# Expert down product in three passes over rounded halves, with W2 split block by block

**Profiler page.** How to read it: one execution, slowest core, us unless ns; L and a number is a source line. 1 busy time by engine, 2 the same in 40 slices (tenths; PEclk the granted TensorE clock), 3 DMA queues, 4 the chain that set the end, 5 groups by cost and what they waited for, 6 DMA issues and landing times.

```text
span 705.6 us, 13199 instructions
## 1 busy us (share of the span) xinstructions
PE 659.5 (93%) x4657; PEld 576.9 (82%) x4657; DVE 262.7 (37%) x608; ACT 306.3 (43%) x1046; POOL 232.0 (33%) x254
## 2 busy tenths in 40 slices
PE   1799899999999999899999989999999999999993
PEld 1577697769777976689899989999999999999992
DVE  3457627872786276563732311111111111111110
ACT  2377525662566258445443533333342333334240
POOL 3075313531352136255477103121221212122221
PEclk9999999999999999899999999999999999999998
DMA  9192100010000100130085226767776767775730
GB/s 287 23 292 52 48 2 1 2 48 1 1 1 1 60 1 21 41 120 1 9 317 190 85 69 182 225 203 220 207 216 192 233 182 246 226 207 160 195 100 1
DMA packets 48491, 82.35 MB, mean 117 GB/s; under 512 B 6220, under 2 KB 35692, under 8 KB 48300
## 3 DMA queue, kind: packets, MB, share of 16 engines
q10 hardware_dynamic: 15392, 42.70, 18.8%
q1 hardware_dynamic: 25788, 30.00, 13.5%
q0 software_dynamic: 7248, 8.81, 7.0%
HBM read 65.56 MB, written 16.84 MB: 117 GB/s over the span
## 4 chain that ended last, share of the span: by engine, by line
PE 81%; DVE 10%; ACT 4%; issue 2%; DMA 1%; POOL 1%; DVEq 0%; ACTq 0%; POOLq 0%
PE bank_s L1131 20%; PE bank_m L1145 19%; PE bank_s L955 4%; PE bank_o L983 4%; ACT pr L770 3%; PE bank_m L209 2%; PE bank_m L211 2%; PE bank_m L210 2%; DVE pT L498 2%; PE bank_t L967 2%; PE bank_s L950 2%; PE bank_q L209 2%; PE bank_t L209 2%; PE bank_q L210 2%; PE bank_q L211 2%
## 5 line engine op out<-in xcount | busy, mean ns | idle before, releaser
L867 ACT ACTIVATE hbT<-bank_s,b_col 128x128 f32<-128x128 f32 x312 | 89.0, 368 | 179.2 <-PE bank_s L1131 166.0
L1145 PE MATMUL bank_m<-we,hbT 128*128 x624 | 141.3, 380 | 0.9 <-DVE yb L718 0.9
L1145 PEld LDWEIGHTS bank_m<-we,hbT 128*128 128x128 f32 x624 | 115.7, 190 | 15.2 <-issue 1.2
L331 POOL TENSOR_TENSOR pr<-pr,rsum 128x480 f32<-128x480 f32 x64 | 63.7, 995 | 153.1 <-DVE rsum L491 153.1
L770 ACT ACTIVATE pr<-bank_s,nmax 128x120 f32<-128x120 f32 x256 | 88.2, 371 | 50.7 <-DVE nmax L487 50.7
L718 DVE TENSOR_TENSOR yb<-bank_m,b_bc 128x256 f32<-128x256 f32 x39 | 16.6, 425 | 222.5 <-PE bank_m L1145 222.5
L419 POOL TENSOR_TENSOR nop<-nop 128x1 f32<-128x1 f32 x39 | 7.1, 183 | 231.3 <-DVE yw L723 231.3
L1131 PEld LDWEIGHTS bank_s<-xsT,w1b 128*128 128x128 f32 x608 | 70.8, 192 | 2.5 <-issue 1.5
L1131 PE MATMUL bank_s<-xsT,w1b 128*128 128x128 f32 x608 | 71.0, 275 | 1.3 <-ACT xsT L873 1.3
L420 POOL DMA_INDIRECT out_dram<-yw,xs x39 | 61.0, 1563 | 6.4 <-POOL nop L419 6.3
L770 ACT ACTIVATION_READ_ACCUMULATOR pr<-bank_s,nmax 128x1 f32 x256 | 55.6, 217 | 0.0
(11 more groups left out here) (234 smaller groups left out, 1321.4 us busy)
## 6 DMA issues: line engine op xcount, KB each, us to landing
w1b<-in_L_ffn_W ACTq DMA_DIRECT2D x18, 1024.0 KB, 5.3
wq_raw<-in_L_ffn_W ACTq DMA_DIRECT2D x9, 1024.0 KB, 5.8
wo_raw<-in_L_ffn_W ACTq DMA_DIRECT2D x9, 1024.0 KB, 5.8
we<-in_L_ffn_W SPq DMA_DIRECT2D x8, 1024.0 KB, 6.6
slots<-padrow SPq DMA_DIRECT2D x1, 5167.5 KB, 24.2
xs<-slots ACTq DMA_DIRECT2D x36, 132.5 KB, 2.4
xg<-in_x SPq DMA_DIRECT2D x4, 512.0 KB, 4.3
out_dram<-xall SPq DMA_DIRECT2D x4, 512.0 KB
```

The lines of the kernel that those rows point to most:

```text
L331: nc.gpsimd.tensor_tensor(pt, pt, rsum[:, n % 2, h, :].rearrange("p (t a) -> p t a", a=1).broadcast_to([P, GT, SK]), ALU.mult).then_inc(s[ ...
L867: last = nc.scalar.activation(hbT[:, i % 2, f, :], bank_h[h][:, c * P:(c + 1) * P], ACT.Silu, bias=b1_col[:, i % 2, f:f + 1])
L1145: last = nc.tensor.matmul(bank_y[:, 0:C], hbT[:, i % 2, f, :], we2[:, bass.ds(slot, 1), f, :].rearrange("p a c -> p (a c)"), start=f == 0, ...
```

**Starting point.**

| | before |
|---|---|
| time, median of 3 (lowest to highest) | 706.71 us (704.34 to 707.02) |
| profiled execution: its time / its span | 707.37 / 705.6 us |
| mean granted TensorE clock | 0.984 |
| busy: TensorE, VectorE, ScalarE, GpSimd | 93%, 37%, 43%, 33% of the span |
| down product, L1145: instructions, busy | 624, 141.3 us |
| idle before L1145 | 0.9 us |
| DMA share, 500 to 600 us | 0.74, 214 GB/s |

**Reference program.**

```python
def _moe_forward(x3, Wg, W1, b1, W2, b2, Ws1, bs1, Ws2, bs2):   # E = 8, top 2, H = 256, F = 1024
    x = x3.reshape(-1, h)                                       # 8 * 256 tokens
    probs = jax.nn.softmax(x @ Wg, axis=-1)
    vals, idx = jax.lax.top_k(probs, 2)
    weights = vals / (jnp.sum(vals, axis=-1, keepdims=True) + 1e-9)
    cw = jnp.zeros((T, E)).at[jnp.arange(T)[:, None], idx].set(weights)
    act = jax.nn.silu(jnp.einsum('th,ehf->tef', x, W1) + b1)
    y = jnp.einsum('tef,efh->teh', act, W2) + b2                # the product that is changed
    out = jnp.einsum('te,teh->th', cw, y)
    return out + 0.1 * (jax.nn.silu(x @ Ws1 + bs1) @ Ws2 + bs2)
```

**Patch.** The hidden activations and W2 are split into rounded halves, and the down product runs as three passes with them. ScalarE writes hh_hi in two copies per block, behind each four SiLUs; VectorE subtracts to get hh_lo. For each block GpSimd copies the whole W2 of its expert (128 x 2048) to w2_hi and VectorE subtracts to get w2_lo; these lie in aT_hi and aT_lo, which the shared expert has left, in two halves by the parity of the block. hh_hi and hh_lo take over the space of xrows. The wait on we_ready moves from TensorE to GpSimd, and the load of an expert's W2 waits for the splits rather than for the down product.

```diff
--- before.py
+++ after.py
@@ -63,7 +63,13 @@
         ident = sb("ident", [P, P], F32)
         identb = sb("identb", [P, P], BF16)
         xall = sb("xall", [P, TILES, C], F32)
-        xrows = sb("xrows", [P, TILES, ROW], F32)
+
+        r = ExitStack()
+        xrows = sb("xrows", [P, TILES, ROW], F32, r)
+        r.close()
+        hh_hi = sb("hh_hi", [P, 2, NF, P], F32R)
+        hh_lo = sb("hh_lo", [P, 2, NF, P], F32R)
+        _xr = sb("xrows_rest", [P, TILES * ROW - 4 * NF * P], F32)
 
 
         w = ExitStack()
@@ -171,7 +177,7 @@
                    ln1 xbo xt ct xt_hi xt_lo ct_hi ct_lo vp v_act v_dve mb qk_q qk_k q_s k_s
                    sc mx ex rc nrm tp pt pv a_hi a_lo wo_d x2 ln2 dv_st dv_ag dv_rs
                    ztp z_hi z_lo lgt lgc xb2 ws1_in ws2_in ws1_hi ws1_lo ws2_hi ws2_lo hp silu h_hi h_lo_pool h_lo_dve yp ysum outst
-                   rexp rdve rpre scat placed ebready b2in we_in we_ready xsT_p xsT_c g1 b1_c hsilu g2 yadd yw_s added nopped""".split()
+                   rexp rdve rpre scat placed ebready b2in we_in we_ready xsT_p xsT_c g1 b1_c hsilu hh_hi_s hh_lo_s w2_hi_s w2_lo_s g2 yadd yw_s added nopped""".split()
         s = {n: sem(n) for n in names}
         wraw_in = [sem(f"wraw_in{i}") for i in range(6)]
         w1_in = [sem(f"w1_in{i}") for i in range(U)]
@@ -194,6 +200,7 @@
         cols = lambda t, n: t[:, :].rearrange("p (k n) -> p k n", n=n)
         w1_home = [t[:, :].rearrange("p (k f) -> p k f", k=KC) for t in (wq_raw, w1b1, wo_raw, w1b3)]
         hT_hi, hT_lo = aT_hi, aT_lo
+        w2_hi, w2_lo = (v[:, :, :].rearrange("p a n -> p (a n)").rearrange("p (r f c) -> p r f c", r=2, f=NF) for v in (aT_hi, aT_lo))
         sh = xg[:, :, :].rearrange("p t c -> p (t c)").rearrange("p (r n) -> p r n", r=2)
         bqk = bias_t[:, 0:3 * PAIRS].rearrange("p (i a) -> p i a", i=3)
         bs1c = bias_t[:, 3 * PAIRS:3 * PAIRS + NF]
@@ -288,7 +295,7 @@
                 store(3)
                 for e in range(2, NE):
 
-                    sp.wait_ge(s["g2"], 1 + sp.value_load(startsi[0:1, e - 1:e], min_val=0, max_val=NBLK))
+                    sp.wait_ge(s["w2_lo_s"], 1 + sp.value_load(startsi[0:1, e - 1:e], min_val=0, max_val=NBLK))
                     load_expert(e)
                     sp.wait_ge(s["we_in"], 16 * (e + 1))
                     sp.sem_inc(s["we_ready"], 1)
@@ -409,8 +416,23 @@
 
                 nc.gpsimd.memset(nop[:, :], 0.0).then_inc(s["nopped"], 1)
                 last_token = pool.to_reg(B * S - 1)
+
+                def split_w2(i):
+                    e = pool.value_load(ebi[0:1, 0, i:i + 1], min_val=0, max_val=NE - 1)
+                    slot = pool.value_load(ebi[0:1, 1, i:i + 1], min_val=0, max_val=1)
+                    pool.wait_ge(s["we_ready"], e + 1)
+                    nc.gpsimd.tensor_copy(w2_hi[:, i % 2, :, :], we2[:, bass.ds(slot, 1), :, :].rearrange("p a f c -> p (a f) c")).then_inc(s["w2_hi_s"], 1)
+                pool.wait_ge(s["ebready"], 1)
+                pool.wait_ge(s["yp"], G * GT)
+                pool.wait_ge(s["we_in"], 32)
+                pool.sem_inc(s["we_ready"], 2)
+                split_w2(0)
+                split_w2(1)
                 pool.wait_ge(s["outst"], 16 * G)
                 for i in range(NBLK):
+                    if i + 2 < NBLK:
+                        pool.wait_ge(s["g2"], i + 1)
+                        split_w2(i + 2)
                     pool.wait_ge(s["yw_s"], i + 1)
                     if i:
                         pool.wait_ge(s["added"], 16 * i)
@@ -708,11 +730,30 @@
                 def bias(i):
                     e = dve.value_load(ebi[0:1, 0, i:i + 1], min_val=0, max_val=NE - 1)
                     nc.vector.tensor_copy(b1_col[:, i % 2, :], b1_all[:, bass.ds(e, 1), :].rearrange("p a f -> p (a f)")).then_inc(s["b1_c"], 1)
+
+                def split_w2(i):
+                    slot = dve.value_load(ebi[0:1, 1, i:i + 1], min_val=0, max_val=1)
+                    dve.wait_ge(s["w2_hi_s"], i + 1)
+                    nc.vector.tensor_tensor(w2_lo[:, i % 2, :, :], we2[:, bass.ds(slot, 1), :, :].rearrange("p a f c -> p (a f) c"),
+                                            w2_hi[:, i % 2, :, :].bitcast(F32), ALU.subtract).then_inc(s["w2_lo_s"], 1)
+
+                def inner_lo(i):
+                    for h in range(2):
+                        q = slice(h * NF // 2, (h + 1) * NF // 2)
+                        dve.wait_ge(s["hh_hi_s"], 2 * i + h + 1)
+                        nc.vector.tensor_tensor(hh_lo[:, i % 2, q, :], hbT[:, i % 2, q, :], hh_hi[:, i % 2, q, :].bitcast(F32),
+                                                ALU.subtract).then_inc(s["hh_lo_s"], 1)
+                dve.sem_inc(s["w2_lo_s"], 1)
                 dve.wait_ge(s["ebready"], 1)
                 bias(0)
                 bias(1)
+                split_w2(0)
+                inner_lo(0)
+                split_w2(1)
                 dve.wait_ge(s["b2in"], 16)
                 for i in range(NBLK):
+                    if i + 1 < NBLK:
+                        inner_lo(i + 1)
                     e = dve.value_load(ebi[0:1, 0, i:i + 1], min_val=0, max_val=NE - 1)
                     dve.wait_ge(s["g2"], i + 1)
                     nc.vector.tensor_tensor(yb[:, i % 2, :], bank_y[:, 0:C], b2_bc[:, bass.ds(e, 1), :].rearrange("p a c -> p (a c)"),
@@ -724,8 +765,8 @@
                                             ALU.mult).then_inc(s["yw_s"], 1)
                     if i + 2 < NBLK:
 
-                        dve.wait_ge(s["hsilu"], 2 * (i + 1))
                         bias(i + 2)
+                        split_w2(i + 2)
 
             @block.scalar
             def _(act):
@@ -867,6 +908,9 @@
                             last = nc.scalar.activation(hbT[:, i % 2, f, :], bank_h[h][:, c * P:(c + 1) * P], ACT.Silu,
                                                         bias=b1_col[:, i % 2, f:f + 1])
                         last.then_inc(s["hsilu"], 1)
+                        act.wait_ge(s["hsilu"], 2 * i + h + 1)
+                        q = slice(h * NF // 2, (h + 1) * NF // 2)
+                        nc.scalar.activation(hh_hi[:, i % 2, q, :], hbT[:, i % 2, q, :], ACT.Copy).then_inc(s["hh_hi_s"], 1)
 
                 def rows_t(i):
                     act.wait_ge(s["xsT_p"], i + 1)
@@ -1106,7 +1150,6 @@
                         down(n // NF)
 
                 pe.wait_ge(s["ebready"], 1)
-                pe.sem_inc(s["we_ready"], 2)
 
                 def rows_t(i):
 
@@ -1133,17 +1176,13 @@
                         last.then_inc(s["g1"], 1)
 
                 def expert_down(i):
-                    e = pe.value_load(ebi[0:1, 0, i:i + 1], min_val=0, max_val=NE - 1)
-                    slot = pe.value_load(ebi[0:1, 1, i:i + 1], min_val=0, max_val=1)
-                    pe.wait_ge(s["hsilu"], 2 * (i + 1))
-                    if i == 0:
-                        pe.wait_ge(s["we_in"], 32)
-                    pe.wait_ge(s["we_ready"], e + 1)
+                    pe.wait_ge(s["hh_lo_s"], 2 * (i + 1))
+                    pe.wait_ge(s["w2_lo_s"], i + 2)
                     if i:
                         pe.wait_ge(s["yadd"], i)
                     for f in range(NF):
-                        last = nc.tensor.matmul(bank_y[:, 0:C], hbT[:, i % 2, f, :], we2[:, bass.ds(slot, 1), f, :].rearrange("p a c -> p (a c)"),
-                                                start=f == 0, stop=f == NF - 1)
+                        last = three(bank_y[:, 0:C], lambda lo: (hh_lo if lo else hh_hi)[:, i % 2, f, :],
+                                     lambda lo: (w2_lo if lo else w2_hi)[:, i % 2, f, :], f == 0, f == NF - 1)
                     last.then_inc(s["g2"], 1)
                 rows_t(0)
                 expert_up(0)
```

**Effect.** The edit cost 0.99% of the run time.

The changed kernel takes 712.24 us (median of 10), the kernel before 705.18 us beside it: a ratio of 1.0099, with a 95% interval of 1.0076 to 1.0123. It is 1% slower where 3% faster was forecast.

The account below looks back on a forecast made before the run. TensorE was taken to bound the expert stage, 7.25 us per block over 39 blocks, 283 of 706 us. At 6.65 us per block 23.4 us are saved, about 2 us lost at the start: 685 us, range 677 to 700.

Parts of the forecast that it names:

- The passes save 0.74 us per block on TensorE: Expert stage's down product: 24 passes take 2.88 us instead of 3.62; 0.6 us per block kept, 23.4 us in all.
- The price of a pass: Down product in the expert stage: passes of 256 columns start 0.12 us apart, as in the shared expert's down product.
- ScalarE's chain: From an up product's start, SiLUs, two rounding copies and xsT copy end near 6.6 us, against 6.51 us of TensorE work.
- VectorE has room: VectorE per block: 0.42 + 0.35 + 0.21 us now, plus 1.4 us for lower halves and at most 2.8 us for W2.
- GpSimd is the doubtful one: GpSimd per block: W2 copy bounded at 4.8 us, near 7 us with DMA issue and waits; would leave about 698 us.
- The way to end slower: GpSimd's W2 copy over 6 us beside VectorE's subtraction; block 8 us, kernel about 735 us; slower by over 0.5%: chance 0.09.
- 2 us lost at the start: Start of the expert stage: xsT of block 1 comes behind two new copies, losing about 2 us of the gain.

**Why the prediction was wrong.**

The main cause: the SiLUs came to wait for a tiny VectorE copy that stands still, or stands behind yw which does, while GpSimd casts W2. (In VectorE's turn for a block come the lower halves, which are the subtractions for hh_lo; yb, the down product with its bias; yw, yb times the routing weight; the bias copy; and the subtraction for w2_lo.) With that copy (eight bias columns per block) moved from behind yw to the head of VectorE's turn, and nothing else changed, the kernel took 689.09 us instead of 712.24, against 706.08 before; the SiLUs' waits for it fell from 119.5 to 15.6 us. Some 5 of these 23 us are another effect, told below. With the cast cut to eight columns and the order kept, the kernel took 692.3 us. The rival was the output's indirect DMA, which lands late and holds up GpSimd. With that DMA left out the bias copy still held the SiLUs in nearly all blocks, and up products were still 7.19 us apart (7.38 in the changed kernel); with the cast cut, it still landed a median 5.5 us after its issue, and most blocks took 6.6 us.

- *The passes save 0.74 us per block on TensorE; 0.6 us of it are kept.* The saving was right, the keeping was not: a block of the changed kernel took 7.38 us in the mean. Its undisturbed up products are 6.6 to 6.8 us apart, 7.25 before, and with the passes alone and no splitting the kernel took 681.69 us against 705.77, 24 us less. The price of a pass, 0.12 us from the shared expert, held.
- *ScalarE's chain, with its two rounding copies, ends at 6.6 us and limits the block.* Mis-sized. With the bias copied earlier it ends 5.85 us after the start of the up product (517.85 to 523.70, the end of xsT), since a wait on ScalarE's own result costs 0.02 us and not the 0.15 assumed. TensorE limits there.
- *VectorE has room.* This is the step that failed. Durations were added up, and a wait of the SiLUs for VectorE was put at nothing: 0.42 + 0.35 + 0.21 us now, 1.4 for lower halves, at most 2.8 for W2. Their sum was about right, with W2 at 2.29 us. But yw and the bias copy do not keep their durations beside a busy GpSimd. In the changed kernel the bias copy lasts 0.16 to 0.26 us outside the cast and up to 2.07 in it, yw 0.35 and up to 2.5; each that starts during a cast ends within 0.2 us of that cast's end. And the sum never asked who waits for the smallest item: the SiLUs of the block after next. From yb to yb the ring over bias copy, SiLUs, rounding copies and lower half takes 7.65 us with the stall and would take 5.9 without, against 6.6 us of TensorE work. In 33 of 39 blocks one of the two operations stood still.
- *GpSimd is the doubtful one, its copy up to 4.8 us.* Its busy time was not the trouble: the cast takes 1.88 us at least, 2.14 in the mean. It costs time by what it makes others wait for.
- *The way to end slower: GpSimd's copy is slowed by VectorE's subtraction, 8 us per block.* The right pair of engines, but the other direction: the cast took 2.46 us at most. When the cast was cut to eight columns and VectorE's subtractions all stayed, the time fell to 692.3 us.
- *2 us lost at the start, since xsT of block 1 comes behind two new copies.* The number was near, in part by luck: from the first up product to the third it took 12.7 us before and 14.3 after. Below are the stretch from the first up product to the second, and the second itself, in the changed kernel, from the windows view (stretch, its length, busy time of PE, PEld, DVE, ACT, POOL, granted clock, DMA share, GB/s).

```profile
408.87:414.89 6.02, 4.03 (x34) 3.82 (x35) 4.69 (x3) 3.74 (x11) 3.73 (x2) 1.00 0.27 90
414.89:420.33 5.44, 5.43 (x35) 5.44 (x35) 4.51 (x4) 1.67 (x5) 0.00 (x0) 0.69 0.00 0
```

TensorE idled 2.0 us of the first stretch, waiting for xsT, against 1.3 before; that 0.7 us is what the forecast meant. Then it ran its second up product at a mean granted clock of 0.69, partly at the lower of its two levels, 1.2 GHz, and took 5.44 us instead of 3.81 before. In the run without the output's DMA the same 2.0 us of idle time were followed by a granted clock of 1.00, and the three up products took 12.7 us. So most of the 1.7 us was the clock, which the forecast did not have and which did not fall in every run.

Not foreseen either was that W2's loads, released earlier, would be issued half a microsecond ahead of a load of rows. Six blocks waited for rows that landed up to 5.7 us after their issue. Those six took 8.1 us in the mean and the other 31 measured ones 7.2, which makes some 5 us in all (an estimate); the run with the bias copied earlier also lost these waits, so its 23 us hold them too.

The trace before held a sign of the main cause. VectorE's normalization of 128 x 256, from SBUF to SBUF like yw, took 381 ns at least and 1,383 ns at most, and every long one lay beside GpSimd operations. From the timeline of the kernel before:

```profile
190.96 1.34 POOL L310 TENSOR_TENSOR xall<-xg,bo_bc 128x512 f32<-128x512 f32 x1
191.07 1.38 DVE L446 TENSOR_SCALAR xrows<-xall,mv,rstd 128x256 f32<-128x256 f32 x1
```

VectorE's starts 0.11 us behind GpSimd's and ends 0.15 us after it. The Trainium skill has the rule, in "SBUF — State Buffer", section "Who interferes with whom": VectorE and GpSimd share a pair of ports to SBUF, and a VectorE copy or tensor-by-scalar operation in a two-port mode, or one with two SBUF inputs against a GpSimd operation that reads SBUF, contends with GpSimd; whichever starts first keeps the pair for its whole instruction. The traces agree as far as they go; ports and modes they do not show. b_col and yw end with the cast, and rewritten with two SBUF inputs, without any gain (712.78 us), they did the same (0.43 us outside, 2.03 us inside). yb, which has one of its two inputs in PSUM, started inside a cast four times and kept its 0.42 us.

**What to carry to other kernels.**

When large operations are given to GpSimd and VectorE at once, do not add up durations: each small operation of the one may last until a large one of the other ends. List who waits for the small ones, and put those that others wait for ahead of the place where the large one starts; here copying eight columns of bias earlier was worth 23 us of 712, some 5 of which were the loads. And when a semaphore that releases loads is moved to an earlier event, look at which small load the large one now stands in front of.

**What was not expected of the hardware.**

- VectorE and GpSimd shut each other out in both directions, and small operations are not spared. GpSimd's operation on a single column, 0.18 us before, took up to 2.3 us where it met VectorE's subtraction of 2.29 us; this is the row of it that ends with the subtraction, in the kernel without the output's DMA (subtraction from 525.82 to 528.11):

```profile
525.82 2.29 DVE L735 TENSOR_TENSOR aT_lo<-we,aT_hi 128x2048 fp32r<-128x2048 f32 x1
525.90 2.26 POOL L441 TENSOR_TENSOR nop<-nop 128x1 f32<-128x1 f32 x1 [0.23 <-DVE yw L762]
```

- GpSimd's cast of 2,048 columns takes 1.88 us, 0.9 ns per column, where its subtraction of 1,024 columns took 2.39 us, 2.3 ns per column.
- The output's indirect DMA landed a median 3.8 us after its issue before, 6.0 us after, 4.3 us with the bias copied earlier and 3.7 us with the DMA issued ahead of the cast. The large subtraction followed the issue by 3.6 to 4.0 us in the last three, so it does not explain this; what does is open.
